# Attention and mixture of experts: second down-projection chunk padded to 128 rows, ten gathers ahead, block 7's PE work reordered

### What is the reference?

```python
# x: 4096 tokens x 256; E=16 experts, K=2, I=176, CAP=128
x = x + xattn(layernorm(x), ctx)                 # first stage
xt = layernorm(x)
scores = sqrt(softplus(xt @ gate_w.T))
_, idx = top_k(scores + gate_b, 2)
w = scores at idx, divided by their sum
buf = zeros(E, CAP, D).at[e, pos].add(xt)        # each expert: its first 128 pairs
g = einsum('ecd,eid->eci', buf, W1); u = einsum('ecd,eid->eci', buf, W3)
out = einsum('eci,edi->ecd', silu(g) * u, W2)    # contraction over I = 176
y = out[e, pos] * w, summed over a token's two experts
shared = (silu(xt @ Ws1.T) * (xt @ Ws3.T)) @ Ws2.T
x = x + y + shared
```

### What was edited?

- The second chunk (64 rows) of each expert's down projection becomes a product over 128 rows. The upper 64 rows of its two operands are zeroed once by POOL, ahead of block 1's H; the weight loads and the first expert's DVE work wait for that.
- Gathers go ahead by 10 instead of 8. Experts 8 to 15 get buffers in the memory of X, and later gathers no longer wait for a buffer.
- On PE, the last gate and up part of block 7 moves from behind the fourth dispatch group to between the third and the fourth. The first chunk of block 7's down projection moves ahead of the transposes of experts 0 and 1; the second stays behind them.

```diff
+    AHEAD = 10
+        XGX = X[:, :, :].rearrange("p n c -> p (n c)")
+        def rows_of(e):
+            if e < XRING:
+                return XG[:, e, :]
+            lo = (e - XRING) * (D + E)
+            return XGX[:, lo:lo + D + E]
...
+            sp.wait_ge(pad_done, 2)
             for e in range(WRING):
                 load_w(e, e)
...
             pool.wait_ge(zt_done, TILES)
+            pool.wait_ge(z_stored[0], 16 * (TILES // 2))
+            pool.wait_ge(z_stored[1], 16 * (TILES // 2))
+            pool.memset(HE[:, :, 1, :], 0.0).then_inc(pad_done, 1)
+            pool.memset(W2[:, :, 1, :], 0.0).then_inc(pad_done, 1)
...
-            for e in range(XRING):
+            for e in range(AHEAD):
                 gather(e)
             pool.wait_ge(joined_out, 32 * JOINS)
             pool.wait_ge(res_stored, 32 * (BLOCKS - JOINS))
             for e in range(E):
-                if e and XRING + e - 1 < E:
-                    pool.wait_ge(ys_done, e)
-                    gather(XRING + e - 1)
+                if e and AHEAD + e - 1 < E:
+                    gather(AHEAD + e - 1)
...
             dispatch(2)
+            block_part(7, 2)
             dispatch(3)
             spare_rows()
-            block_part(7, 2)
...
                 pe.matmul(ye_bank[q][:, 0:D], HE[0:IA, q, 0, :], W2[0:IA, r, 0, :], start=True, stop=False)
-                pe.matmul(ye_bank[q][:, 0:D], HE[0:IB, q, 1, :], W2[0:IB, r, 1, :], start=False, stop=True).then_inc(ye_ps, 1)
+                pe.matmul(ye_bank[q][:, 0:D], HE[:, q, 1, :], W2[:, r, 1, :], start=False, stop=True).then_inc(ye_ps, 1)
...
             block_down(BLOCKS - 2)
+            block_down(BLOCKS - 1, (0,))
             pe.wait_ge(out_lists_done, 1)
             expert_t(0)
             expert_t(1)
-            block_down(BLOCKS - 1)
+            block_down(BLOCKS - 1, (1,))
             expert_gu(0)
...
+            dve.wait_ge(pad_done, 2)
             xe(0)
```

More of the change, by code:

```diff
@@ L264, in xattn_moe_kernel @@
         w_in = [sem(f"w_in{i}") for i in range(WRING)]
-        xg_in = [sem(f"xg_in{i}") for i in range(XRING)]
+        xg_in = [sem(f"xg_in{i}") for i in range(E)]
         xe_t, xe_done, ge_done, se_done, he_done, ye_ps, ye_done = (
             sem("xe_t"), sem("xe_done"), sem("ge_done"), sem("se_done"), sem("he_done"), sem("ye_ps"), sem("ye_done"))
-        move_hot, ys_done, merged = sem("move_hot"), sem("ys_done"), sem("merged")
+        pad_done, move_hot, ys_done, merged = sem("pad_done"), sem("move_hot"), sem("ys_done"), sem("merged")
         added = [sem(f"added{i}") for i in range(2)]
@@ L429, in gather @@
             def gather(e):
-                pool.indirect_dma_start(out=XG[:, e % XRING, :], out_offset=None, in_=z_rows,
-                                        in_offset=bass.IndirectOffsetOnAxis(ap=idx[:, e:e + 1], axis=0)).then_inc(xg_in[e % XRING], 16)
+                pool.indirect_dma_start(out=rows_of(e), out_offset=None, in_=z_rows,
+                                        in_offset=bass.IndirectOffsetOnAxis(ap=idx[:, e:e + 1], axis=0)).then_inc(xg_in[e], 16)
             pool.wait_ge(z_stored[0], 16 * (TILES // 2))
@@ L601, in expert_ys @@
                 act.activation(YS[:, q, :], ye_bank[q][:, 0:D], ACT.Identity, bias=0.0,
-                               scale=XG[:, e % XRING, D + e:D + e + 1]).then_inc(ys_done, 1)
+                               scale=rows_of(e)[:, D + e:D + e + 1]).then_inc(ys_done, 1)
             block_dn(7)
@@ L785, in block_gu, with block_down, down_first @@
                     block_part(m, k)
-            def block_down(m):
+            def block_down(m, chunks=(0, 1)):
                 q = m % 2
+                if 0 in chunks:
+                    down_first(m, q)
+                if 1 in chunks:
+                    down_second(q)
+            def down_first(m, q):
                 if m < BLOCKS - 1:
@@ L796, in block_down, with down_second @@
                               start=(j % 2 == 0), stop=False, skip_group_check=True)
+            def down_second(q):
                 for j in range(2):
@@ L857, in _ @@
             dispatch(2)
+            block_part(7, 2)
             dispatch(3)
             spare_rows()
-            block_part(7, 2)
             def expert_t(e):
-                q, x = e % 2, e % XRING
-                pe.wait_ge(xg_in[x], e // XRING * 16 + 16)
+                q = e % 2
+                pe.wait_ge(xg_in[e], 16)
                 after(pe, xe_done, e - 1)
                 for c in range(2):
-                    last = pe.transpose(xe_ps[q][:, c * P:(c + 1) * P], XG[:, x, c * P:(c + 1) * P], ident[:, :])
+                    last = pe.transpose(xe_ps[q][:, c * P:(c + 1) * P], rows_of(e)[:, c * P:(c + 1) * P], ident[:, :])
                 last.then_inc(xe_t, 1)
```

### What did one profiled run look like?

The page is one execution under the profiler, slowest core; times in us unless marked ns, Lnnn a source line. Parts: engine busy times, 40 slices in busy tenths (PEclk is TensorE's granted clock), DMA queues, the critical chain, the costliest instruction groups (busy, mean ns, idle before and its releaser), DMA issues.

```text
span 344.2 us, 9827 instructions
## 1 busy us (share of the span) xinstructions
PE 315.9 (92%) x3016; PEld 224.7 (65%) x3017; DVE 256.2 (74%) x844; ACT 207.6 (60%) x448; POOL 193.0 (56%) x274
## 2 busy tenths in 40 slices
PE   7778889999999999999999999999999999999990
PEld 5556767777777777777777664455555668777760
DVE  4899999999999999998987421669999435454450
ACT  2577687787878787878788565597544043322320
POOL 3766656656565756574756113315658573877551
PEclk9899999999999999999999999999999899999996
DMA  6904841121212121212122211597574946999342
GB/s 168 238 33 100 243 133 40 47 55 45 58 36 66 37 66 37 66 37 66 37 65 56 56 63 61 163 265 106 69 87 61 124 139 190 254 254 240 43 46 31
DMA packets 54999, 34.26 MB, mean 100 GB/s; under 512 B 30080, under 2 KB 51952, under 8 KB 54976
## 3 DMA queue, kind: packets, MB, share of 16 engines
q1 hardware_dynamic: 48640, 26.49, 28.9%
q0 software_dynamic: 6336, 7.47, 14.2%
HBM read 19.01 MB, written 14.94 MB: 99 GB/s over the span
## 4 chain that ended last, share of the span: by engine, by line
PE 44%; issue 20%; POOL 17%; DVE 12%; POOLq 1%; ACT 1%; DMA 1%; SPq 0%; DVEq 0%; ACTq 0%
PE PS L730 13%; PE PS L878 6%; POOL QKT L400 6%; POOL rstd L390 5%; PE PS L795 4%; POOL XH L379 3%; PE PS L887 3%; PE PS L896 3%; PE PS L800 2%; DVE rp L1000 2%; DVE MX L1019 2%; PE PS L886 2%; DVE KH L1010 2%; POOL KBD L235 2%; PE PS L719 2%
## 5 line engine op out<-in xcount | busy, mean ns | idle before, releaser
L379 POOL TENSOR_TENSOR XH<-XH,zero 128x128 f32<-128x128 f32 x64 | 28.1, 460 | 56.2 <-ACT XH L481 56.2
L730 PE MATMUL PS<-ZT,WS 128*112 128x512 f32 (+1 forms) x96 | 45.9, 618 | 0.0
L390 POOL TENSOR_TENSOR rstd<-var_in,neghalf 128x3 f32<-128x3 f32 (+2 forms) x40 | 30.9, 772 | 24.8 <-DVE negmean L984 18.9
L1019 DVE TENSOR_REDUCE MX<-PS 128x16 bf16<-128x1024 f32 x32 | 38.9, 1216 | 4.2 <-PE PS L686 4.2
L664 PE MATMUL PS<-QKT,KBD 64*128 64x128 f32 x512 | 37.2, 285 | 0.0
L719 PE MATMUL PS<-WO,OT 128*128 128x256 f32 x128 | 36.2, 405 | 0.5 <-issue 0.5
L450 POOL DMA_INDIRECT out<-YE,idx_out x16 | 25.2, 1575 | 16.8 <-DVE YE L1200 8.8
L400 POOL TENSOR_TENSOR QKT<-rp 128x384 f32<-128x384 f32 x32 | 32.8, 1025 | 3.0 <-PE PS L672 0.6
L512 ACT ACTIVATE Z<-X,shift,rstd 128x256 f32 (+1 forms) x32 | 19.2, 599 | 25.1 <-POOL shift L392 25.1
L518 ACT ACTIVATE PT<-PS 128x1024 f32<-128x1024 f32 x32 | 32.2, 1007 | 2.6 <-PE PS L672 2.6
L664 PEld LDWEIGHTS PS<-QKT,KBD 64*128 64x128 f32 x512 | 31.1, 188 | 2.2
(11 more groups left out here) (177 smaller groups left out, 737.4 us busy)
## 6 DMA issues: line engine op xcount, KB each, us to landing
W<-w SPq DMA_DIRECT2D x16, 352.0 KB, 3.6
z_rows<-Z SPq DMA_DIRECT2D x32, 128.0 KB, 1.8
out<-X SPq DMA_DIRECT2D x32, 128.0 KB, 1.7
out<-ZT POOLq DMA_DIRECT2D x12, 256.0 KB, 5.6
VBD<-ctx SPq DMA_DIRECT2D x128, 8.0 KB, 2.0
X<-x SPq DMA_DIRECT2D x1, 2048.0 KB, 10.9
W<-w SPq DMA_DIRECT2D x16, 112.0 KB, 3.8
X<-x SPq DMA_DIRECT2D x1, 1024.0 KB, 6.6
```

The source lines that it names most:

```text
L379: pool.tensor_tensor(hs[:, :, 1 - h, :], xs[:, :, h, :], zero[:, :].unsqueeze(1).to_broadcast([P, 16, 8]), ALU.add).then_inc(swap_done, 1)
L390: pool.tensor_tensor(rstd[:, q, lo:hi], var_in[:, q, lo:hi], neghalf[:, lo:hi], ALU.pow).then_inc(rstd_done, 1)
L730: last = pe.matmul(B[bank][0:hi - lo, :], WS13[:, c, lo:hi], ZT[:, c, cols], start=(c == 0), stop=(c == 1))
L1019: dve.tensor_reduce(MX[:, q, :], PS[:, 2:4, :].rearrange("p n (a k) -> p (n a) k", k=S), AX.X, ALU.max).then_inc(max_done, 1)
```

### How fast was the old version?

| what | value |
|---|---|
| median of three runs | 345.46 us |
| the profiled execution: its own time / its span | 346.33 us / 344.2 us |
| PE busy | 315.9 us (92%) |
| VectorE (DVE) busy | 256.2 us (74%) |
| ScalarE (ACT) busy | 207.6 us (60%) |
| POOL busy | 193.0 us (56%) |
| PE between block 6's down part and block 7's | 1.26 us, two pairs of transposes in it |
| H of block 1 written by POOL, from / its readers on PE from | 213.90 us / 228.14 us |
| first expert's gate and up products begin | 283.54 us |
| first scatter-add issued / waits 4.7 us for | 290.08 us / the last stores of the blocks |
| the last three scatter-adds issued at | 331.71, 333.98, 336.21 us |

### Did it help?

New time over old: 0.9885, so faster.

| | before | after |
|---|---|---|
| median | 345.46 us (3 runs), 345.40 with one more run beside the new kernel | 340.42 us (4 runs, 339.79 to 342.36) |
| ratio after to before | | 0.9885, 95% interval 0.984 to 0.993 |
| profiled execution: its own time / span | 346.33 / 344.2 us | 342.36 / 340.3 us |
| PE's last product starts | 334.07 us | 327.04 us |
| last result of an expert (YE, by DVE) starts | 334.91 us | 327.92 us |

The change is faster by about 1.2%, some 4 to 5 us. The table holds the finding: PE and the experts' results end 7.0 us earlier, but the last scatter-add, from which the end is always 8.0 us away, is only 3.9 us earlier.

What follows compares the result with a forecast made beforehand. The prediction took PE to bound the kernel from the first expert on, at 3.23 us per expert, with POOL as the new limit to watch. Its terms, 6.2 + 1.7 - 0.6 - 0.3 = 7.0 us, gave 338.5 us, range 337.2 to 341.3.

Steps and rivals of the forecast that it cites:

- The padding takes 6.2 us off PE: Experts' 64-row product and merge on PE: 0.43 us each instead of 0.63, 16 x 0.20 + 15 x 0.20 = 6.2 us.
- Block 7's part regains 1.7 us at the full clock: Block 7's last gate and up part on PE, between two dispatch groups: 1.7 us instead of 3.4 us.
- 0.5 us given back around the transposes: Block 7's split down projection: transposes (0.44 us) no longer fill a wait for ACT's copy; 0.6 us off with a late first gather.
- The reason that was read into the slow part: Block 7's part ran at clock 0.52 right behind 2.7 us of unbroken small dispatch products; the part before at 1.00.
- The memsets are free: POOL's zeroing delays block 1's H by 2 us against 14 us of slack, and weight loads as much, far ahead of use.
- A tail of 0.3 us for POOL: End of the experts: POOL falls some 3 us behind, catches up; 0.3 us off for a tail paced by scatter landings.
- The way to a slower kernel that the forecast held strongest: Scatters 3.2 us apart through 16 experts, starting 1.5 us later, end the kernel at about 347 us; chance of slower 0.03.

### Why was the prediction right in its direction and wrong in its size?

The forecast was 338.5 us, 2.0% under 345.46 us, with a range of 337.2 to 341.3. The median was 340.42 us, inside that range; by the ratio of 0.9885, which compares with the kernel before run beside it, it is 341.5 us, just above the range. By that ratio the gain is 4.0 us, a little over half of the 7.0 us forecast.

**Main cause.** The gain comes from padding the 64-row product to 128 rows, and it is cut short because the scatter-adds of the results take over as the limit. In the two traces PE's last product starts 7.0 us earlier (334.07 and 327.04 us), and the last scatter-add only 3.9 us earlier (336.21 and 332.33 us); the span shrank by 3.9 us. Without the weight loads of experts 7 to 15 the same PE work ended with the last scatter-add at 329.80 us and a span of 337.6 us, 6.6 us under that of before. The forecast took off 0.3 us for this limit; the traces show 3.1 us.

**The padding takes 6.2 us off PE: right.** The forecast read 0.20 us of excess in the 64-row product and 0.20 us in the merge behind it, as a weight load that can't overlap. The traces bear it out: before both weight loads 0.33 us went by idle and then each started together with its product, and with 128 rows each starts 0.2 us ahead of it. Both products now follow at 0.43 us, PE's step per expert went from 3.23 to 2.84 us, and from the first expert's gate and up to the last merge PE takes 44.6 us instead of 50.5, 5.9 us less. With only this product back on 64 rows, both took 0.63 us again and the time was 344.15 us, against 344.82 us for the kernel before on that chip. This agrees with the Trainium skill, page "TensorEngine Tiling (Array Packing)", section "Key Properties": changing the tiling mode, not just the tile, drains the engine. A 64-row product between 128-row ones would change it twice, if the row count picks the mode; the runs show the exposed loads and their price, not the mode.

**Block 7's part regains 1.7 us at the full clock: right on PE, with little or nothing to show at the end.** It took 1.75 us at a granted clock of 1.00 instead of 3.36 us at 0.52. With 0.5 us given back around the transposes, as forecast, the first expert's products began 1.1 us earlier (282.45 and 283.54 us). But the first scatter-add moved by only 0.2 us (290.08 to 289.85 us): the lists come 1.9 us later (first gather at 276.46 instead of 274.56 us), and ten gathers instead of eight, 1.25 us each, stand ahead of it. The padding alone took 341.41 us and the whole change 341.30 us on the same chip. With only this part put back into the changed kernel the time was 342.76 us, a ratio of 0.9918 against 0.9885: about 1.1 us slower, with intervals that overlap, although its part ran at the full clock in the trace. What that kernel loses, if anything, stays open. The reason that was read into the slow part, the unbroken dispatch, is only partly borne out: with the old order the clock fell in two traces of three, with the new one in none of five.

**The memsets are free: right, with a detail off.** The forecast took the H written at 213.90 us for block 1's and expected a delay of 2 us; it is block 0's. The memsets ran behind it, from 216.92 to 218.76 us, in POOL's idle time, and block 1's H came at 219.38 us, as before (219.29). The real slack was about 7 us, from the end of that H to its readers at 228.14, and not 14, and none of it was used.

**A tail of 0.3 us for POOL: the step that failed.** The forecast saw the right place. It said that POOL would fall behind by some 3 us, as gather and scatter-add take 3.18 us to issue against PE's 2.84, and then catch up, its last scatters 2.2 us apart. It left 0.3 us. Measured are 3.1 us: the last scatter-add went from 1.3 to 4.4 us behind its result (both counted from the start of DVE's work on the result; this distance is the lag below). So the term that failed is the price of the scatter-adds: it was built on POOL's issue time, and the landings under the load of the weight loads set the pace. Three things were missed.

- The issue time is not what sets the pace while weights are loaded. Scatter-add e waits for the landing of e - 2. PE now asks for two scatter-adds in 2 x 2.84 = 5.7 us, POOL's issue time with a gather each allows two in 6.4 us, and measured were 7.6, 7.1 and 6.5 us for two. The lag grew to 6.8 us at the eighth scatter-add. Without the weight loads, where landings took 3.7 to 4.9 us, it was 3.5 us there, close to the 3 us that was forecast from the issue time alone, and 1.8 us at the last one, 0.5 us more than before the change. With the six late gathers left out instead, POOL still idled up to 4.0 us for landings.
- The landings were slow before the change too, and hidden: 5.4 to 5.7 us until 312 us (three of seven are known in that trace), but PE then asked for two scatter-adds in only 2 x 3.23 = 6.5 us. After the change a second trace of the same kernel has 5.4 to 6.6 us. A faster PE also asks for its weights faster (241 GB/s before, 285 GB/s after, between 290 and 312 us), which may account for the rise. This part is not shown apart: with the 64-row product back, at 260 GB/s, landings took 5.8 to 6.3 us.
- The catching up is slow. The last eight scatter-adds come 2.27 us apart: two of them take a landing of 3.8 us and about 0.75 us from there to the next issue. The results come 2.56 us apart. That wins 2.4 us in all.

The way to a slower kernel that the forecast held strongest named the right mechanism, each scatter-add waiting for the landing of the one two before, but kept a spacing of 3.2 us for all sixteen. Measured were 3.5 us over the first seven gaps and 2.27 us over the last eight, so it costs a part of the gain and not more than it. The wait can't simply be dropped: the Trainium skill, page "DMA: Bandwidth & Descriptors", section "Rules for kernel authors", says that an accumulating DMA beside another write of the same bytes can lose one of them, and to wait for the earlier DMA's semaphore. No run here shows that, as none left the wait out.

### What carries over to other kernels?

Where a product of few rows stands among full ones, compare the start distances of it and of its successor with those of a full one; if both are longer, pad it with zeroed rows. Before booking a gain on the bounding engine, follow each of its results to the end of the program, and price the next limit by its landing times under the load of that stretch, and not by its issue time alone: a landing that the slower engine hid can be longer than the faster one allows. A gain upstream of a queue that starts at a fixed time, as the reordering here, is worth little more than what the queue's start moves.

### What did the runs show of the hardware that was not expected?

- The granted clock behind the 32 dispatch products fell in the kernel before (0.52 over 3.4 us) and in the padding alone (0.62 over 3.1 us), but not in the changed kernel with block 7's part put back behind them, where PE's work stands in the same order there (1.00). One order of instructions gave both, so a single trace doesn't show that an order makes the clock fall. The Trainium skill, page "TensorE: Matmul & The Clock Gate", section "What's actually happening", calls the length of the throttled start of a kernel run-variable; here a fall in mid-kernel varied likewise.
- An indirect scatter-add of 128 rows of 1 KB lands 3.6 us after its issue at the least, and took up to 7.2 us under load (in the kernel without the late gathers). With two in flight, and about 0.75 us from a landing to the next issue, that is one each 2.27 us without load, however short POOL's own 1.55 us are.
